# First attention tiles started from a shorter list of loads, with four modulation rows computed later in column strips

### What is the reference?

```python
mod = (silu(c) @ wmod).reshape(2, 6, 1, 512)           # c: (2, 512), wmod: (512, 3072)
sa, ca, ga, sb, cb, gb = (mod[:, i] for i in range(6))
ga = (2 * (ga >= 0) - 1) * maximum(abs(ga), 0.25)      # gb likewise
h = layernorm(x) * (1 + ca) + sa                       # x: (2, 1024, 512)
q, k, v, g = h @ Wq.T + bq, h @ Wk.T + bk, h @ Wv.T + bv, sigmoid(h @ Wg.T + bg)
q, k = elu(rope(q)) + 1, elu(rope(k)) + 1              # 16 heads of 32
# over chunks of 64 tokens: S += k^T v, Z += sum k; out = g * (q S) / (q Z + 1e-6)
x = x + ga * (out @ Wo.T + bo)
h = layernorm(x) * (1 + cb) + sb
# shared FFN (512 x 1408) plus 32 experts (512 x 352, top 4, room for 64 tokens each)
x = x + gb * ffn(h)
```

### Which lines change?

The staging slots go: each weight has a place of its own, in scratch, in buffers that the first tiles don't use yet, or where later modulation rows will lie, and is loaded and split in two halves. Only `sa` and `ca` are computed ahead of the tiles, with three products on zeros ahead of them; their copies are shared by ScalarE and VectorE. The splits of v, q, g and o are placed inside the first steps. The other four rows come from products with 32 columns each (`c_few`), written to four strips of 32 partitions of one bank, for a quarter of the contraction at a time, between projections of tiles 0 and 1. ScalarE and GpSimd finish the rows, which are stored to memory and read back broadcast over the partitions; the FFN reads `gb` from the same store. The transposes of tile 1's input move ahead of tile 0's q projection. The diff, cut to its core:

```diff
+def at_tile(j, b, jt, bt):
+    return isinstance(j, int) and (j, b) == (jt, bt)
 def run_steps(eng, step, tail, prepare=lambda part: None):
-    prepare(0)
-    step(-1, 0)
-    step(-1, 1)
-    prepare(1)
-    step(0, 0)
-    prepare(2)
-    step(0, 1)
-    prepare(3)
-    step(1, 0)
-    step(1, 1)
+    for part, first in enumerate(((-1, 0), (-1, 1), (0, 0), (0, 1), (1, 0), (1, 1))):
+        prepare(part)
+        step(*first)
...
-        mod = {n: sb(f"mod_{n}", [P, B, D]) for n in ("sa", "ca1", "ga", "gabo", "sb", "cb1")}
+        mod = {n: sb(f"mod_{n}", [P, B, D]) for n in ("sa", "ca1")}
+        late_mods = sb("late_mods", [P, 4, B, D])
+        mod.update((n, late_mods[:, i]) for i, n in enumerate(("ga", "gabo", "cb1", "sb")))
...
+        stage = {"sa": scratch[:, 0:4 * D], "ca": scratch[:, 4 * D:8 * D], "k": scratch[:, 8 * D:12 * D],
+                 "v": flat(after_o[:]), "q": flat(after_q[:]), "g": late_mods[:, 2:4].rearrange("p i b n -> p (i b n)"),
+                 "o": flat(after_o[:])}
+        late_stage = [late_mods[:, i:i + 2].rearrange("p i b n -> p (i b n)") for i in (0, 2, 0, 2)]
+        free = logits[:].rearrange("p t e -> p (t e)")
+        wr_raw = free[:, 0:KC * RW]
+        c_few = free[:, KC * RW:KC * RW + KC * 32].rearrange("p (c b m) -> p c b m", c=KC, b=B)
+        row_a, row_t, bo_rows = h2[0], h2[1], proj
...
-        jobs = ["sa", "ca", "k", "v", "q", "g", "ga", "o", "cb", "sb", "gb"]
...
-        parts = [jobs[:6], jobs[6:-1], jobs[-1:]]
...
+        mod_bank = {"sa": psS[:, 0], "ca": psS[:, 1]}
+        late_bank = bank[2]
+        LATE = ("ga", "sb", "cb", "gb")
+        ROWS = ("gb", "ga", "cb", "sb")
+        row_set = lambda n, count=1: slice(32 * ROWS.index(n), 32 * (ROWS.index(n) + count))
...
+                    for h in range(2):
+                        sp.dma_start(half(stage[n], h), wsrc[n][:, both_halves(h)]).then_inc(stage_in[n][h], 16)
+                def load_late(c):
+                    sp.dma_start(late_stage[c], wmod_late[c][:, 2 * D:6 * D]).then_inc(late_in[c % 2], 16)
...
                     if part == 0:
                         sp.dma_start(cT[:], io["c"]).then_inc(c_in, 16)
-                        for n in parts[0][:NSTAGE]:
-                            load(n)
-                        sp.dma_start(proj[:, 0:KC * RW].rearrange("p (c n) -> p c n", c=KC),
+                        load("sa")
+                        load("ca")
+                    elif part == 1:
+                        load("k")
+                    elif part == 2:
+                        load_bias("k", bias_k)
+                        sp.dma_start(cos_t[:], io["cos"]).then_inc(k_small_in, 16)
+                        sp.dma_start(sin_t[:], io["sin"]).then_inc(k_small_in, 16)
+                        load("v")
+                        for n, bt in (("v", bias_v), ("q", bias_q), ("g", bias_g)):
+                            load_bias(n, bt)
+                        sp.dma_start(group_mask[:], io["mask"]).then_inc(small_in, 16)
+                        sp.dma_start(wr_raw.rearrange("p (c n) -> p c n", c=KC),
                                      io["wr"].rearrange("(p c) n -> p c n", c=KC)).then_inc(small_in, 16)
-                        for n, bt in (("k", bias_k), ("v", bias_v), ("q", bias_q), ("g", bias_g)):
-                            sp.dma_start(bt[:], io[f"b{n}"].partition_broadcast(P)).then_inc(small_in, 16)
-                        sp.dma_start(mod["gabo"][:, 0, :], io["bo"].partition_broadcast(P)).then_inc(small_in, 16)
-                        sp.dma_start(cos_t[:], io["cos"]).then_inc(small_in, 16)
-                        sp.dma_start(sin_t[:], io["sin"]).then_inc(small_in, 16)
-                        sp.dma_start(group_mask[:], io["mask"]).then_inc(small_in, 16)
-                        for n in parts[0][NSTAGE:]:
-                            load(n)
-                    elif part == 1:
-                        for n in parts[1] + parts[2]:
-                            load(n)
+                        load("q")
+                        load("g")
                     elif part == 3:
-                        sp.wait_ge(mod_ready, copies_before["gb"] + 4)
-                        for bb in range(B):
-                            sp.dma_start(scr["gb"][:, bb, :], x2[bb][:]).then_inc(gb_out, 16)
+                        load_late(0)
+                        sp.wait_ge(lo_done, split_done("v"))
+                        load("o")
+                        sp.wait_ge(lo_done, split_done("g"))
+                        load_late(1)
+                        sp.dma_start(bo_rows[row_set("ga"), :], io["bo"].partition_broadcast(32)).then_inc(bo_in, 16)
+                    elif part == 4:
+                        sp.wait_ge(mod_mm, 3)
+                        load_late(2)
+                        sp.wait_ge(mod_mm, 4)
+                        load_late(3)
+                    elif part == 5:
+                        sp.wait_ge(mod_act, 9)
+                        sp.wait_ge(mod_pool, 6)
+                        sp.dma_start(scr["mods"][0:4].rearrange("m b d -> (m b) d"), row_a[0:P:16, :]).then_inc(rows_out, 16)
+                        sp.dma_start(scr["mods"][4], row_t[row_set("ga"), :][0:32:16, :]).then_inc(rows_out, 16)
+                        sp.wait_ge(rows_out, 32)
+                        for n, m in (("gabo", 4), ("ga", 1), ("cb1", 2), ("sb", 3)):
+                            sp.dma_start(mod[n], scr["mods"][m].partition_broadcast(P)).then_inc(mod_in, 16)
...
+                    if not real(j, b, 3):
+                        pool.wait_ge(mod_in, 64)
...
+                    gates, ga = row_set("gb", 2), row_set("ga")
+                    pool.wait_ge(mod_act, 7)
+                    then(pool.tensor_scalar(row_a[gates, :], row_t[gates, :], 0.0, 2.0, ALU.is_ge, ALU.mult))
+                    then(pool.tensor_scalar(row_a[gates, :], row_a[gates, :], -1.0, None, ALU.add))
+                    then(pool.tensor_tensor(row_t[gates, :], row_t[gates, :], row_a[gates, :], ALU.mult))
...
+                def sa_rows(bb):
+                    act.wait_ge(mod_mm, 1)
+                    for top in range(2):
+                        nc.scalar.copy(mod["sa"][64 * top:64 * top + 64, bb, :], mod_bank["sa"][64 * bb:64 * bb + 64, :])\
+                            .then_inc(mod_act, 1)
+                def ca_rows():
+                    act.wait_ge(mod_mm, 2)
+                    for top in range(2):
+                        nc.scalar.activation(mod["ca1"][64 * top:64 * top + 64, 1, :], mod_bank["ca"][64:128, :],
+                                             ACT.Identity, bias=1.0).then_inc(mod_act, 1)
+                def late_rows():
+                    act.wait_ge(mod_mm, 2 + KC)
+                    act.wait_ge(lo_done, split_done("o"))
+                    gates, cb, sb_ = row_set("gb", 2), row_set("cb"), row_set("sb")
+                    nc.scalar.copy(row_t[gates, :], late_bank[gates, :]).then_inc(mod_act, 1)
+                    nc.scalar.activation(row_a[cb, :], late_bank[cb, :], ACT.Identity, bias=1.0).then_inc(mod_act, 1)
+                    nc.scalar.copy(row_a[sb_, :], late_bank[sb_, :]).then_inc(mod_act, 1)
                 def prepare(part):
                     if part == 0:
                         act.wait_ge(c_in, 16)
                         nc.scalar.activation(cS[:], cT[:], ACT.Silu).then_inc(csilu_act, 1)
-                    for n in parts[part] if part < 2 else []:
-                        if n not in MODS:
-                            slot_in(act, n)
-                            nc.scalar.copy(w_hi[n][:], stage[slot[n]].rearrange("p (c n) -> p c n", c=KC))\
-                                .then_inc(hi_done, 1)
-                    if part == 0:
-                        act.wait_ge(small_in, 144)
-                        nc.scalar.copy(wr_hi[:], proj[:, 0:KC * RW].rearrange("p (c n) -> p c n", c=KC))\
-                            .then_inc(csilu_act, 1)
+                        sa_rows(0)
+                        sa_rows(1)
+                        w_high("k", 0)
+                        w_high("k", 1)
+                        ca_rows()
+                    elif part == 2:
+                        w_high("v", 0)
+                        w_high("v", 1)
+                        w_high("q", 0)
+                        w_high("q", 1)
+                        hT_high(0, 0, bank[3])
+                        w_high("g", 0)
+                        w_high("g", 1)
+                        act.wait_ge(small_in, 80)
+                        nc.scalar.copy(wr_hi[:], wr_raw.rearrange("p (c n) -> p c n", c=KC)).then_inc(csilu_act, 1)
+                    elif part == 3:
+                        w_high("o", 0)
+                        w_high("o", 1)
...
+                def w_low(n, h):
+                    dve.wait_ge(hi_done, split_done(n) - 1 + h)
+                    nc.vector.tensor_tensor(w_lo[n][:, both_halves(h)], half(stage[n], h), raw(w_hi[n][:, both_halves(h)]),
```

(174 more changed lines are left out.)

102 lines of the change are left out of this document (49 added, 53 removed).

### What does the profiler show before the change?

How to read it: one execution, slowest core, us unless ns; L and a number is a source line. 1 busy time by engine, 2 the same in 40 slices (tenths; PEclk the granted TensorE clock), 3 DMA queues, 4 the chain that set the end, 5 groups by cost and what they waited for, 6 DMA issues and landing times.

```text
span 927.6 us, 12127 instructions
## 1 busy us (share of the span) xinstructions
PE 864.3 (93%) x4415; PEld 630.7 (68%) x4416; DVE 533.7 (58%) x893; ACT 202.0 (22%) x349; POOL 239.0 (26%) x221
## 2 busy tenths in 40 slices
PE   3579899999999999998999999999999999999995
PEld 1256677777777777786786766676677576666674
DVE  3777999989999998866832332222233122133357
ACT  1321222222222223233112131111222111122111
POOL 0112455544444445410001211212221120221100
PEclk9789999999999999998999999999999999999998
DMA  8710212222221213439359868875878695892564
GB/s 303 258 68 1 90 69 93 79 68 68 68 79 68 83 64 106 164 118 365 115 155 373 278 205 312 270 275 191 288 244 289 230 338 182 283 282 74 184 232 182
DMA packets 65132, 166.83 MB, mean 180 GB/s; under 512 B 12352, under 2 KB 12992, under 8 KB 64448
## 3 DMA queue, kind: packets, MB, share of 16 engines
q1 hardware_dynamic: 51328, 121.94, 37.8%
q10 hardware_dynamic: 8640, 31.46, 9.0%
q0 software_dynamic: 5120, 12.85, 5.7%
HBM read 140.25 MB, written 25.97 MB: 179 GB/s over the span
## 4 chain that ended last, share of the span: by engine, by line
PE 50%; DVE 3%; issue 1%; ACT 0%; DMA 0%; DVEq 0%; ACTq 0%
PE psum L100 35%; PE psum L1734 8%; PE psum L1754 5%; PE psum L1720 1%; DVE acc L1496 1%; PE psum L1742 1%; DVE rows L185 0%; ACT area L177 0%; DVE area L189 0%; DVE acc L1490 0%; DVE acc L1482 0%; DMA tables<-in_tables 0%; PE psum L1709 0%; PE psum L1699 0%; DVE acc L1564 0%
## 5 line engine op out<-in xcount | busy, mean ns | idle before, releaser
L100 PE MATMUL psum<-area 128*128 128x512 f32 x1056 | 256.9, 398 | 7.4 <-DVE area L166 3.8
L100 PEld LDWEIGHTS psum<-area 128*128 128x128 f32 x1056 | 196.7, 190 | 62.3 <-issue 18.1
L100 PE MATMUL psum<-area,hT 128*128 128x512 f32 x768 | 196.9, 405 | 12.4 <-DVE hT L774 11.2
L100 PEld LDWEIGHTS psum<-area,hT 128*128 128x128 f32 x768 | 141.0, 190 | 47.8 <-DVE hT L774 14.4
L100 PE MATMUL psum<-tokens,area 128*128 128x512 f32 x528 | 127.5, 394 | 0.0
L1356 POOL DMA_INDIRECT x_scratch<-ye,row_of_slot x32 | 45.8, 1430 | 313.0 <-DVE ye L1512 217.7
L100 PEld LDWEIGHTS psum<-tokens,area 128*128 128x128 f32 x528 | 97.4, 188 | 24.4 <-issue 4.9
L185 DVE TENSOR_TENSOR rows<-sil,psum 128x512 f32<-128x512 f32 x44 | 30.2, 687 | 120.3 <-PE psum L100 119.7
L456 POOL TENSOR_TENSOR scratch<-scratch,sin_t 128x512 f32<-128x512 f32 x32 | 52.9, 1655 | 108.3 <-DVE scratch L702 96.5
L1734 PE MATMUL psum<-wx_gu,xs 128*64 128x352 f32 x512 | 79.3, 462 | 0.0
L1734 PEld LDWEIGHTS psum<-wx_gu,xs 128*64 128x64 f32 x512 | 35.3, 137 | 39.7 <-issue 39.7
(11 more groups left out here) (146 smaller groups left out, 1002.3 us busy)
## 6 DMA issues: line engine op xcount, KB each, us to landing
wx_gu<-in_wg_x SPq DMA_DIRECT2D x32, 704.0 KB, 6.8
wx_gu<-in_wu_x SPq DMA_DIRECT2D x32, 704.0 KB, 9.3
wx_dn<-in_wd_x SPq DMA_DIRECT2D x32, 512.0 KB, 5.7
tokens<-h2T_scratch ACTq DMA_DIRECT2D x6, 2048.0 KB, 9.2
area<-h2T_scratch ACTq DMA_DIRECT2D x6, 2048.0 KB, 9.3
h2T_scratch<-h2T SPq DMA_DIRECT2D x16, 512.0 KB, 2.9
scratch<-in_wmod SPq DMA_DIRECT2D x6, 1024.0 KB, 5.6
wx_dn<-in_wd_x SPq DMA_DIRECT2D x32, 192.0 KB, 6.2
```

The lines of the kernel that those rows point to most:

```text
L100: last = nc.tensor.matmul(out, l, r, start=start and n == 0, stop=stop and n == len(passes) - 1)
```

### What were the times without the change?

| what | value |
|---|---|
| median of 3 runs | 929.76 us (929.56 to 930.72) |
| the profiled execution's own time | 929.39 us |
| its span | 927.6 us |
| mean granted TensorE clock | 0.981 |
| TensorE matmul busy | 864.3 us (93%) |
| VectorE busy | 533.7 us (58%) |
| ScalarE busy | 202.0 us (22%) |
| GpSimd busy | 239.0 us (26%) |

### What happened to the run time?

The edit saved 3.5% of the run time.

The kernel after takes 897.59 us (median of 4 runs, 896.83 to 898.5) against 929.66 us (median of 4 runs, 929.56 to 930.72): 32.1 us less, a ratio of 0.9654 with a 95% interval of 0.9639 to 0.9669. The profiled execution spans 896.5 us at a mean granted clock of 0.989 and took 898.5 us, the slowest of the four. The forecast was 908.5 us, range 901 to 917: the side was right, the size was not.

What follows compares the result with a forecast made beforehand. The prediction took TensorE to bound the running tiles and a VectorE list to bound the start; 26 - 3 - 1 - 2 = 20 us, plus 1 us for the clock, off 929.66 us gave 908.5 us, range 901 to 917.

Steps and rivals of the forecast that it cites:

- tile 0 starts earlier by: Ahead of tile 0: the first k projection starts near 22 us instead of 48.11, a gain of 26 us.
- splits inside the first tiles: VectorE in the first steps: splits of v, q, g and o, 9.2 us, partly in its waits, cost 3 us.
- late products, net of gb's: TensorE: 16 matmuls cost 4 us side by side; about 3.6 us of gb's leaves step (0, 1); 1 us lost.
- chain of GpSimd rows, store and broadcast: Late rows' path through GpSimd and memory: may hold the first output projection by 2 us.
- clock: Granted clock: less idling gives a gain of 1 us.
- What bounds the start: Ahead of tile 0: a VectorE list, five splits of 2.29 us and the rows' arithmetic and copies, sets the start.
- How early: Path to tile 0: sa and ca products end 2 us sooner; norm, transpose, hT and k split take about 7 us.
- What comes back: First tiles: moved splits cost 3 us, late products 1 us, the GpSimd, store and broadcast chain 2 us.
- A term put at nothing: Tile 1's transposes, moved ahead of tile 0's q projection: the prediction's sum has no term for them.
- Strips: Late products on TensorE: 14 us one after the other, 4 us if the four strips run side by side.
- The slow side: Strips in turn cost 10 us more, a stalled memory round trip 15 us: about 934 us; chance of slower 0.03.

### Why was the forecast wrong in size, and what made the kernel faster?

The main cause of the measured outcome: tile 0 starts 28.8 us earlier, at 19.33 us instead of 48.11, because only sa, ca, the input tile and k's weights stand ahead of it, and almost nothing of that lead is given back: 28.2 us of it stand at the end of the attention. With the splits of v, q and g ahead of the tiles again, tile 0 started at 29.40 us and the kernel took 909.05 us; with those, o's split and the four late rows' products ahead, it started at 43.25 us and the kernel took 920.83 us, against 897.59 us. Neither slot waits (898.26 us with those of v's, q's and g's loads put back) nor the warm-up alone (900.64 us without it) explain it. The second cause, which the forecast didn't price, is that tile 1's transposes moved ahead of tile 0's q projection; it keeps the lead from shrinking.

| step of the forecast | forecast | measured |
|---|---|---|
| tile 0 starts earlier by | 26 us | 28.8 us |
| splits inside the first tiles | -3 us | -0.65 us for q's and g's |
| late products, net of gb's | -1 us | with the chain behind them: -1 us at most |
| chain of GpSimd rows, store and broadcast | -2 us | in the row above |
| tile 1's transposes moved ahead | not priced | +3.5 us by the traces, +4.9 us by the medians |
| tiles 0 to 3 together | -6 us | -0.56 us |
| clock | +1 us | +2.7 us behind the attention; in the first tiles about -2.9 us, within the -0.56 |

- **What bounds the start (right in kind).** The forecast took the list ahead of tile 0 as the path, and the two kernels that put parts of it back show that. It said that the list was VectorE's, five splits and the rows' arithmetic. That is not the whole. With the splits of v, q and g ahead again, VectorE waited 2.99 us for ScalarE, which had waited 3.37 us for q's load. In the kernel before, VectorE waited 3.21 us ahead of v's split for ScalarE's copy, and ScalarE 8.37 us for v's load, so the list is of loads, copies and splits in turn. ScalarE's row there:

```profile
22.55 1.90 ACT L520 CAST area<-scratch 128x2048 fp32r<-128x2048 f32 x1 [8.37 <-DMA scratch<-in_wv]
```

- **How early (a size, 2.8 us short).** I had the products of sa and ca end 2 us sooner; they ended 2.9 us sooner, at 13.55 us. I then gave norm, transposes, copies and k's split about 7 us; they took 5.8 us, since k's split runs while TensorE transposes.
- **What comes back (the step that failed, 5.4 us).** The forecast took 6 us off for the splits, late products and chain that move into the first tiles; 0.56 us came back. Two parts of this can be told apart. About 2 us is too high a price for the moved work: with the transposes put back in their old place the first tiles lost 4.0 us of the lead, not 6. The tiles weren't full; each waits along a chain between VectorE, GpSimd, ScalarE and TensorE. Without the late rows' products, copies and broadcasts the kernel took 898.22 us, no less than with them (its trace gives 1.0 us). With the 4.7 us of q's and g's splits taken out of tile 0, the attention gained 0.65 us beyond the later start, and with o's split and the late products taken out as well, 3.3 us. Single traces of kernels with the same tiles differ by 0.8 us here, so 0.65 and 1.0 us are at the limit of what they can tell.
- **A term put at nothing (the other 3.5 us of the same step).** The diff moves tile 1's transposes and their copies ahead of tile 0's q. I described the move and priced nothing. With it undone alone the kernel took 902.45 us, 4.9 us more, or 3.5 us by the trace up to the last tile, and tile 0 lasted 22.6 us instead of 17.5 (1.4 of it by q's projection at a lower clock, 4.40 us against 3.04). In the kernel before TensorE stood 4.96 us there. This gain pays for most of what the moved work would cost in the old order: from k projection to k projection the first four tiles changed by -4.7, +5.8, -2.1 and +1.5 us, in all 0.56 us of the lead lost.
- **Strips (right).** The forecast left open whether the four strips run side by side (4 us) or in turn (14 us). Eight recorded instructions took 1.06 us, where 16 of full width took 7.13: per instruction 0.13 us against 0.45, a factor of 3.4. Its net of gb's products, 4 us less 3.6, is 0.4 us and not the 1 us of its sum. The Trainium skill, page "TensorEngine Tiling (Array Packing)", section "Theoretical Speedup", gives up to 4x for a dimension of at most 32; this trace agrees, with 3.4 of it.
- **Clock (1 us forecast; not one term).** Behind the attention, two places that ran slower in the kernel before gave 1.4 and 1.3 us. After the same idle time of 2.10 us one trace has the lower clock and the other hasn't, and of the six kernels with a part of the change undone one has it (4.45 us) and five haven't; the pair of FFN products took 8.50 us before and 7.08 to 7.36 us in all seven others. What decides it isn't shown, and I would not count on it. In the first tiles it went the other way: in the kernel after, three rows at a lower clock took 7.68, 4.31 and 4.60 us where such rows take 5.87, 3.04 and 3.07 at full clock, 4.6 us in all; in the kernel before, two took 4.46 and 3.38 us, 1.7 us in all. So, by this estimate, the clock took back inside the tiles about what it gave behind them.
- **The slow side.** The forecast named strips in turn and a stalled round trip, 934 us. The round trip didn't stall: GpSimd waited 1.47 us for the broadcast rows and VectorE 0.66 us for GpSimd, while TensorE had projections to do.

### What carries over to other kernels?

Ahead of a pipelined loop, ask for each load and each piece of preparation which tile first needs it; the start moves by all that can be put off, and first tiles that wait along dependent chains can take much of it for little: here, taking the splits of q, g and o and the late products out of them again gave 3.3 us. Before pricing moved work at its duration, look for idle time in the same stretch, and price every reordering in the diff by the wait that stood at its old place: here moving one tile's transposes was worth 3.5 to 4.9 us. Check by undoing one part, and follow the lead over the trace: here it stayed at 28.2 us over the tiles that weren't edited, and where it jumped behind them, the rows ran at another clock. And look at what an added piece stands in the way of: the warm-up products won 2.86 us on the products behind them and delayed them by 1.26.

### What did the runs show of the hardware?

- Taking out 4 x 1.06 us of products made the kernel no faster by its medians: the waits for the next evictions grew, from 2.1 to 3.2 us and from 1.2 to 2.2 us.
- The granted clock can fall behind short waits. In the kernel without the late products tile 1's v projection took 4.62 us after a wait of 2.23 us, with a granted clock of 0.81 from 41 to 50 us, and in the kernel after 3.06 us after a wait of 1.25 us. But a wait's length doesn't settle it: the first output projection of the tail followed a wait of 2.10 us in both kernels, and took 4.31 us before and 2.92 us after.
- A strip group takes 1.06 us at full clock and 1.94 us right after waits for loads of 12.30 and 3.95 us (granted clock 0.50 from 25 to 43 us, the lower of the two levels), so strips follow the clock as full products do.
- A split of 128x2048, done as two halves, takes 2.35 us on VectorE alone, but 3.44 us (from 25.45 us) and 3.49 us (from 48.78 us) when GpSimd runs a product of two tiles in the same stretch (2.07 us from 25.73, 1.75 us from 48.29). GpSimd's own steps on 64 partitions x 512 took 1.3 to 2.4 us, about what its product of two tiles takes on 128 partitions (1.66 us in the mean of 32).
